# Vision tower on 8 cores: pair 31's values in the keys' bank, its last weights in smaller pieces, no unread products behind the step sizes, scan batches of 3,4,4,4,4,3,2

## The diff under test

It does four things. The values of pair 31 are made in the bank `ps_kq`, which waits for the copy of pair 31's keys instead of the copy of pair 30's values; they are made in chunks of 3, 2 and 1, ahead of the placing of pair 31, and the mix of pair 30 follows them. The second half of pair 31's value weights comes in two transfers of 2 and 1 chunks. In the last group the three unread products behind `step_size` are gone, and `stack_rest0` follows `softplus1`. In all groups the scan batches hold 3,4,4,4,4,3,2 tiles instead of 2,4,4,4,4,4,2.

```diff
-        starts = [0, *range(SCAN_TILES // 2, NT, SCAN_TILES), NT]
+        starts = [0, 3, 7, 11, 15, 19, 22, NT]
...
     names = ("center unread1 attn_turn unread1 project unread5 soften step_bias token_turn unread1 step_size "
-             "unread3 softplus0 copy_bc0 spread0 stack0 stack_rest0 softplus1 split0 decay0 spread1 copy_bc1 "
-             "decay1 split1 scan0 spread2 stack1 read0 decay2 stack_rest1 spread3 output0 scan1 decay3 scan2 "
...
+             "softplus0 copy_bc0 spread0 stack0 softplus1 stack_rest0 split0 decay0 spread1 copy_bc1 decay1 "
+             "split1 scan0 spread2 stack1 read0 decay2 stack_rest1 spread3 output0 scan1 decay3 scan2 spread4 "
...
     order.append(("v", 2, final - 1))
     order.append(("copy_v", 0, final - 1))
+    order.append(("v", 0, final))
     order.append(("place", 0, final))
-    order.append(("v", 0, final))
-    order.append(("mix", 0, final - 1))
     order.append(("v", 1, final))
     order.append(("v", 2, final))
     order.append(("copy_v", 0, final))
+    order.append(("mix", 0, final - 1))
     order.append(("mix", 0, final))
...
+        def values_bank(n):
+            return ps_kq if n == NPAIR - 1 else ps_v
...
                 for i in range(2):
-                    sp.dma_start(ring[:, at + i * PIECE // 2:at + (i + 1) * PIECE // 2],
-                                 a["wv"][n, i]).then_inc(v_loaded[n % RING][i], 16)
+                    chunks = 2 if n == NPAIR - 1 and i == 1 else KT // 2
+                    sp.dma_start(ring[:, at + i * PIECE // 2:at + i * PIECE // 2 + chunks * 2 * D],
+                                 a["wv"][n, i][:, 0:chunks * 2 * D]).then_inc(v_loaded[n % RING][i], 16)
+                if n == NPAIR - 1:
+                    sp.dma_start(ring[:, at + PIECE - 2 * D:at + PIECE],
+                                 a["wv"][n, 1][:, 2 * 2 * D:]).then_inc(last_values_loaded, 16)
...
-                if part == 0 and n:
+                if part == 0 and n == NPAIR - 1:
+                    pe.wait_ge(kq_copied, NPAIR)
+                elif part == 0 and n:
                     pe.wait_ge(v_copied, n)
...
-                for k in ((0, 1, 2), (3,), (4, 5))[part] if n == NPAIR - 1 else (2 * part, 2 * part + 1):
+                for k in ((0, 1, 2), (3, 4), (5,))[part] if n == NPAIR - 1 else (2 * part, 2 * part + 1):
...
+                    if n == NPAIR - 1 and k == KT - 1:
+                        pe.wait_ge(last_values_loaded, 16)
                     for e in range(2):
-                        last = mm(ps_v[64 * e:64 * e + NB, 0:D], xring[:, n % (2 * XRING), k, e, :], weights(n, k, e)[2],
+                        last = mm(values_bank(n)[64 * e:64 * e + NB, 0:D], xring[:, n % (2 * XRING), k, e, :], weights(n, k, e)[2],
                                   k == 0, k == KT - 1)
...
-                fn(v_sb[:, n - g.p0, 0:D], ps_v[:, 0:D], ACT.Copy).wait_op(v_done, n + 1, "sem-ge").then_inc(v_copied, 1)
+                fn(v_sb[:, n - g.p0, 0:D], values_bank(n)[:, 0:D], ACT.Copy).wait_op(v_done, n + 1, "sem-ge").then_inc(v_copied, 1)
```

More of the change, by code:

```diff
@@ L110, in last_steps @@
     names = ("center unread1 attn_turn unread1 project unread5 soften step_bias token_turn unread1 step_size "
[4 rows of a table removed]
-             "finish store")
[4 rows of a table added]
+             "store")
     parts = [(name.rstrip("0123456789"), name) for name in names.split()]
@@ L341, in vit_tower @@
             sem(s) for s in ("bv_loaded", "ones_ready", "by_token_ready", "rows_copied"))
-        stored = sem("stored")
+        last_values_loaded, stored = sem("last_values_loaded"), sem("stored")
         ident_ready, ident_bf_ready, tables_ready, quads_ready, spread_ready, psum_zero, consts_ready, lnsum_ready, pool_consts_ready = (
```

## The program it belongs to

```python
# 64 patches n of 768 numbers, each with weights of its own; B = 64 images
q = einsum('bnf,nfd->bnd', flat, Wq) + bq          # k and v alike, d = 192
scores = einsum('bnd,cnd->nbc', q, k) / sqrt(192)
attn = einsum('nbc,cnd->bnd', softmax(scores), v)  # images attend to images, for each patch
att = layernorm(attn) * ln_g + ln_b + flat @ p1_w + p1_b
h = softmax(att @ w0 @ w1 @ w2 @ w3 @ w4 (+ biases) + att @ p2_w + p2_b)
h = concat([cls_tok, h])                           # 65 tokens
x = layernorm(h)                                   # selective scan over the tokens
delta = softplus(x @ Wd.T + bd)
state = exp(-delta * lam) * state + delta * (x @ WB.T)     # 192 x 16 states
h = h + (state * (x @ WC.T)).reshape(.., 3072) @ Wout.T + bout
h = h + int8_matmul(clip(round(layernorm(h) / 0.02)), weight_t) * 0.0002 + bias
```

## Baseline

| | before |
|---|---|
| time, median of 3 runs | 465.77 us (464.88 to 466.55) |
| profiled execution: time | 466.78 us |
| profiled execution: span of the slowest core (core 7) | 465.2 us |
| spans of the 8 cores | 460.9 to 465.2 us |
| PE busy | 415.4 us (89%) |
| DVE busy | 134.3 us (29%) |
| ACT busy | 122.5 us (26%) |
| POOL busy | 28.1 us (6%) |
| DMA | 138.72 MB, mean 298 GB/s |

### Profiler output for the unedited kernel

How to read it: one execution, slowest core, us unless ns; L and a number is a source line. 1 busy time by engine, 2 the same in 40 slices (tenths; PEclk the granted TensorE clock), 3 DMA queues, 4 the chain that set the end, 5 groups by cost and what they waited for, 6 DMA issues and landing times.

```text
span 465.2 us, 11313 instructions; the slowest of 8 cores (460.9 to 465.2 us)
## 1 busy us (share of the span) xinstructions
PE 415.4 (89%) x4562; PEld 310.0 (67%) x4562; DVE 134.3 (29%) x391; ACT 122.5 (26%) x445; POOL 28.1 (6%) x84
## 2 busy tenths in 40 slices
PE   0999999999999999999778889977799899899774
PEld 0999977677667676777546667755567677565664
DVE  4000011022312146730002376200014573001584
ACT  1021111123601246321102562211124632112551
POOL 0000000000100002100010021000100200100020
PEclk9988888887888888999779999989788999999879
DMA  7999998999999999999999999999999999991000
GB/s 200 347 293 365 328 353 276 303 334 338 334 335 345 335 327 318 343 333 334 336 334 343 333 338 334 340 333 337 330 334 332 345 341 329 339 328 67 1 1 9
DMA packets 23085, 138.72 MB, mean 298 GB/s; under 512 B 2789, under 2 KB 3386, under 8 KB 14458
## 3 DMA queue, kind: packets, MB, share of 16 engines
q1 hardware_dynamic: 22080, 137.09, 88.2%
q10 hardware_dynamic: 954, 0.89, 0.6%
HBM read 137.58 MB, written 0.40 MB: 297 GB/s over the span
## 4 chain that ended last, share of the span: by engine, by line
PE 65%; DMA 21%; DVE 4%; ACT 3%; issue 2%; POOL 2%; SPq 1%; ACTq 0%; POOLq 0%
DMA ring<-in_wkq 19%; PE ps_kq L442 18%; PE ps_w L442 18%; PE ps_v L442 12%; PE ps_o L442 9%; PE ps_att L442 3%; PE ps_mix L442 3%; PE ps_att L568 3%; DMA ring<-in_w3t 2%; DVE work L1101 1%; ACT d_stack L876 1%; SPq L427 1%; DVE work L1111 1%; POOL d_part L1196 1%; DVE work L1093 1%
## 5 line engine op out<-in xcount | busy, mean ns | idle before, releaser
L442 PE MATMUL ps_kq<-ring,xring 128*8 128x96 f32 (+1 forms) x2304 | 126.4, 299 | 17.5 <-DMA ring<-in_wkq 17.1
L442 PEld LDWEIGHTS ps_kq<-ring,xring 128*8 128x8 f32 (+1 forms) x2304 | 93.6, 114 | 36.6 <-issue 27.5
L442 PE MATMUL ps_v<-ring,xring 128*64 128x192 f32 x768 | 90.3, 360 | 0.3 <-ACT v_sb L798 0.3
L442 PEld LDWEIGHTS ps_v<-ring,xring 128*64 128x64 f32 x768 | 49.7, 144 | 24.9 <-issue 16.9
L1006 DVE TENSOR_TENSOR kT_sb<-ps_att,p 96x256 f32<-96x256 f32 x32 | 13.5, 421 | 157.9 <-PE ps_att L568 157.9
L442 PE MATMUL ps_o<-wout,work 128*128 128x192 f32 (+1 forms) x240 | 43.2, 349 | 1.2 <-DVE work L1111 1.0
L885 ACT ACTIVATE work<-ps_w,neglam 128x128 f32<-128x128 f32 (+1 forms) x120 | 32.4, 349 | 25.5 <-DVE work L1093 25.3
L442 PEld LDWEIGHTS ps_o<-wout,work 128*128 128x128 f32 (+1 forms) x240 | 33.1, 175 | 4.6 <-DVE work L1111 2.8
L1101 DVE TENSOR_TENSOR_SCAN work<-work 128x544 f32<-128x544 f32 (+3 forms) x35 | 33.2, 949 | 0.4 <-ACT work L885 0.3
L803 ACT ACTIVATE prob<-ps_att,smax 40x64 f32<-40x64 f32 x32 | 9.9, 309 | 85.4 <-DVE smax L1017 85.4
L1188 POOL COPY xown<-xring 128x96 f32<-128x96 f32 x32 | 10.1, 344 | 311.9 <-DMA xring<-in_x 242.6
(11 more groups left out here) (159 smaller groups left out, 374.6 us busy)
## 6 DMA issues: line engine op xcount, KB each, us to landing
ring<-in_wkq SPq DMA_DIRECT2D x64, 1152.0 KB, 26.4
ring<-in_wv SPq DMA_DIRECT2D x64, 576.0 KB, 24.1
xring<-in_x SPq DMA_DIRECT2D x16, 768.0 KB, 26.9
ring<-in_w3t SPq DMA_DIRECT2D x3, 768.0 KB, 12.4
work<-in_w2t SPq DMA_DIRECT2D x1, 2304.0 KB, 19.8
wout<-in_w1t SPq DMA_DIRECT2D x1, 2304.0 KB, 26.5
wout<-in_wout SPq DMA_DIRECT2D x1, 2304.0 KB, 17.6
ring<-in_w SPq DMA_DIRECT2D x1, 576.0 KB, 6.3
```

The lines of the kernel that those rows point to most:

```text
L442: return nc.tensor.matmul(o, l, r, start=start, stop=stop, skip_group_check=True)
```

## Timing with the edit

Faster: a run takes 0.7% less time than it did.

The changed kernel takes 463.17 us (median of 6 runs, 462.17 to 464.35) against 466.16 us (median of 6, 464.88 to 467.5): ratio 0.993, 95% interval 0.990 to 0.9959, so 0.4 to 1.0% faster.

A forecast was written before the change was run, and what follows sets the result against it. Weight stream bounds up to pair 31, then one chain of PE, ACT, DVE and POOL steps to the store. Tail cuts 0.7 + 0.8 + 0.57 + 0.4 = 2.5 us, kept as 2.3: 463.5 us, range 462.1 to 465.4.

The forecast's parts named there:

- The weight stream stays as it is: Up to pair 31: the weight stream sets the time, unchanged; waits hold 26.5 us on the last key weights.
- The values: a wait of 0.30 us and a mix of 0.4 us go, 0.7 us: Pair 31's values: no wait in the keys' bank, mix of pair 30 under the last copy; 0.7 us gained.
- Without the unread products the first inputs start 1.1 us earlier: Step sizes: DVE's first inputs, second split and POOL's chain start about 1.1 us earlier; about 0.8 us is left.
- The batches: 0.57 us of DVE and 0.4 us of products less at the end: Last batches: batch 5 one tile smaller, 0.57 us of DVE; last twelve products become ten, 0.4 us.
- ACT's copies in another order cost something: Allowance for the new order of ACT's copies: gain kept at 2.3 us instead of 2.5 us.
- The strongest way to a slower time: PE idles to the low clock, last ten products 1.9 us longer, late weights cost 0.7 us; near 466.5 us.

## Looking back

### Why the prediction was right in the sum and wrong in its terms

The forecast was 463.5 us, 2.3 us gained in the part behind the last weights; measured were 463.17 us and 2.99 us. The time came nearer than the gain, because the forecast was counted from 465.77 us, a median of three runs, where six runs give 466.16 us.

The main cause: three products that nothing reads stood in PE's queue ahead of the first spread, the product that repeats the step sizes over the states. With them alone put back, the changed kernel's tail (from the copy of the last keys to the last DVE operation, median of eight cores) grew from 38.68 to 40.72 us, 1.88 us of it from the layernorm on, where they stand, and the ratio of its time to the kernel before went from 0.993 to 0.9973. The values of pair 31 are the second cause: with them alone put back the tail grew by 1.10 us. The batches are none: with the old batches put back it shrank by 0.20 us. The three make 2.78 us of the 3.07 us by which the tail became shorter. The rest fits the clock: the products cost 2.2 us on cores at the half clock, and five of eight cores ran them so in the kernel before, three in the run with them put back.

- *The weight stream stays as it is.* Right. The copy of the last keys starts at 417.56 us before and 417.40 us after (medians of eight cores), though PE's busy time on the slowest core fell from 415.4 to 391.0 us.
- *The values: a wait of 0.30 us and a mix of 0.4 us go, 0.7 us.* Right in kind, too small: 1.08 us. With the mix alone put back between the values 0.44 us returned, as forecast. The wait was mis-sized: the rest of the change to the values brings 0.64 us, where the row of the kernel before said 0.30 us. That row counts only the idle time directly before the instruction. The end of the products ahead, the placing of pair 31's softmax weights (0.29 us) and the wait for the copy all lay in the 1.51 us from the start of pair 30's last products to that of pair 31's first, which became 0.70 us; the placing then takes 0.22 us behind the first half. The Trainium skill, "Perfetto Trace Analysis", section "Per-instruction lifecycle: what the profiler-reported window actually captures", says that waiting for a semaphore lies outside an instruction's window. These rows agree: the 0.30 us stand ahead of the products and not in their 1.20 us, which are 1.15 us in the changed kernel.
- *Without the unread products the first inputs start 1.1 us earlier, POOL's chain too, and after the larger first batch 0.8 us is left.* Right in mechanism, and on the core whose row gave the price also in size: there the six records took 1.77 us, the first input moved 1.11 us and the third scan 0.90 us. But five of the eight cores ran them in 2.10 us, at half the clock, and on the median core the first input moved 1.53 us and the third scan 1.42 us, even after the extra tile. With the same products in PE's idle time behind the second spread the tail was 38.27 us: their place cost the time, not their work.
- *The batches: 0.57 us of DVE and 0.4 us of products less at the end, for about 0.3 us that the first batch fills.* This is the step that failed: about 0.7 us were to be gained, and 0.20 us were lost. Against the old batches the end is shorter by only 0.12 us up to the last scan and 0.20 us behind it, and the third scan starts 0.52 us later. The forecast took the work that leaves DVE and PE for time, and left out what they then wait for. DVE now waits 0.34 us for the fifth spread, which stands behind six records of output products (four with the old batches). With the unread products moved behind the second spread five cores had the clock at 1.00 there and no such wait, and their third to last scan took 8.85 us, 0.55 us less than with the old batches, close to the 0.57 us of the forecast. The last ten products follow sixteen others without a break (26 records in 5.14 us on core 7), where the last twelve of the kernel before had begun after 0.36 us of waiting for DVE. Nor was the wait for POOL's chain a free place for the extra tile. With the unread products put back, cores that ran them in 2.10 us still took about 0.2 us more from the layernorm on than such cores of the kernel before, whose order of ACT's copies differs too.
- *ACT's copies in another order cost something, so 2.3 instead of 2.5 us.* Wrong: with the old order of those copies alone the tail was 38.72 instead of 38.68 us.
- *The strongest way to a slower time, PE at the low clock in the last products and late weights.* It did not come. On the slowest core the granted clock was back at 1.00 from 450 us on, before the last ten products. It was 0.50 from 436 to 448 us, where DVE sets the pace, and DVE's waits for PE there are 0.23 and 0.34 us.

That the sum came nearer than its parts is luck: the surplus of the two mis-sized terms covered the loss of the failed one. On the core whose rows gave the prices the tail lost 2.58 us, where the terms added up to 2.5 us.

What the two smaller pieces of the last weights bring by themselves was not tried. No core's products of pair 31 waited for weights in the profiled executions of the two kernels, nor in that with the values as before, where the second half comes in one transfer; one core of the changed kernel waited 0.19 us for the weights of pair 30.

### What to carry to other kernels

Work that only fills time must stand in an engine's queue behind what others wait for, not ahead of it: the same products cost 1.9 us ahead of the first spread and nothing behind the second. When work is moved from one batch to another, price what each engine will wait for after the move and not only the work: 0.97 us were to leave the end here, 0.32 us came off. And price PE's work from all cores of a run, since one core's row is one draw of the clock.

### What the runs showed of the hardware

From the layernorm's beginning to the last layernorm the changed kernel takes 28.42 to 28.49 us on all eight cores. With the unread products put back it takes 29.58 to 30.69 us, and the cores of one execution differ by 1.1 us: the same six records took 1.16 us at a granted clock of 1.00 and 2.10 us at 0.50. In the kernel before they took 1.16 us on core 6, whose clock was 1.00 from 434 to 440 us, and up to 2.10 us on others.

A busy PE did not keep its clock up. On core 7 of the kernel before PE was busy for 1.16 us from 432 to 434 us, for 1.86 us from 434 to 436 us and for all of the 2 us from 436 to 438 us, and the granted clock was 1.00, 1.00 and 0.51. On core 0 PE was busy for all of the 4 us from 432 to 436 us, and the clock was 1.00 in the first half and 0.55 in the second.
